# Routed experts of the first layer: fixed places per expert, with choice, scatter and shared experts in one stage

### Which function is being tuned?

```python
def _L0_ffn_ref(x, Wg, W1, W2, W3, Ws1, Ws2, Ws3):
    TOP_K, CAP_FACTOR = 4, 4
    xf = x.reshape(T, D)
    scores = jax.nn.softmax(xf @ Wg, axis=-1)
    weights, indices = jax.lax.top_k(scores, TOP_K)
    ...
    C = CAP_FACTOR * P // E
    y = jnp.zeros_like(xf)
    for e in range(E):
        pos = jnp.nonzero(pair_expert == e, size=C, fill_value=P)[0]
        ...
        xg = xf[tok]
        out = swiglu(xg, W1[e], W2[e], W3[e]) * w[:, None]
        y = y.at[tok].add(out)
    z = swiglu(xf, Ws1, Ws2, Ws3)
    return (y + z).reshape(B, S, D)
...
x = x + _L0_attn_ref(_layernorm(x, axis=-1), ...)
x = x + _L0_xattn_ref(_layernorm(x, axis=-1), ctx_1024, ctx_1024, ...)
x = x + _L0_ffn_ref(_layernorm(x, axis=-1), ...)
x = x + _L1_attn_ref(_layernorm(x, axis=-1), L1_attn_A, L1_attn_BC)
...
```

### What does the change do?

`places` gets 2048 fixed rows for each of the 32 experts (65,664 rows where there were 20,608), so a row's place depends only on the tokens up to its own batch. The first three stages become one: for each batch, unrolled, logits, softmax, choice, ranks and places follow each other, between the matmuls of the shared experts, and the batch's 16 scatters are issued as soon as its places stand. The rows and gates have four buffers (one per batch in turn). Logits are computed with the tokens on the partitions. The logits of a batch wait on the batch before; `add`, which adds the shared experts' result of the batch before to `x`, comes ahead of the choice. After the last batch VectorE makes a table that gives each of the 160 tiles its expert and its first row in `places`, and works out where each pair's result will lie in the packed `outputs`. In the last stage SyncE reads the first rows of eight tiles at a time from that table into registers and loads from there; the work on a tile is as before. Clearing takes 64 DMAs of 8 x 128 rows, where it took 23 of 7 x 128. Lines of `normed_and_logits` and the old choice are removed (they are printed above).

```diff
--- before.py
+++ after.py
...
-def normed_and_logits(nc, ctx, name, x, ident, stats, mean, rstd, w_gate, n_exp, xnT, logits, earlier):
...
+        tile_row = k.sb("tile_row", [1, TILES + 2 * UNROLL], I32)
...
+            SLOTS = len(scattered)
+            xg = k2.sb("xg", [P, SLOTS, TB, D + E])
+            xT = k2.sb("xT", [P, 2, DC, S])
...
+                    sp.dma_start(wg[:], w_gate.rearrange("(c p) n -> p c n", p=P)).then_inc(wg_loaded, 16)
                     for n in range(NS):
                         sp.dma_start(sw1[:, n].rearrange("p c n -> p (c n)"), w_in[E + n]).then_inc(loaded, 16)
                         sp.dma_start(sw2[:, n, :], w_out[E + n]).then_inc(loaded, 16)
                         sp.dma_start(w1[:, n:n + 8].rearrange("p e c n -> p e (c n)"), w_in[n:n + 8].rearrange("e p n -> p e n"))\
...
+                    for b in range(B):
+                        pool.wait_ge(placed, b + 1)
                         for j in range(TB):
                             for n in range(TOP):
+                                nc.gpsimd.indirect_dma_start(
+                                    out=places[:, :], out_offset=bass.IndirectOffsetOnAxis(ap=place[:, b * TB + j, n:n + 1], axis=0),
+                                    in_=xg[:, b % SLOTS, j, :], in_offset=None).then_inc(scattered[b % SLOTS], 16)
                     for sem in scattered:
+                        pool.wait_ge(sem, 16 * TOP * TB * B // SLOTS)
...
+                    def logits(b):
+                        pe.wait_ge(xT_ready, b * DC + DC)
+                        if b:
+                            pe.wait_ge(exp_go, b)
+                            pe.wait_ge(ranked, b)
+                        for j in range(TB):
+                            for c in range(DC):
+                                last = nc.tensor.matmul(logit[:, j, :], xT[:, b % 2, c, j * P:(j + 1) * P], wg[:, c, :],
+                                                        start=(c == 0), stop=(c == DC - 1))
+                        last.then_inc(lp_full, 1)
...
+                    def ranking(b):
+                        pe.wait_ge(sel_ready, b + 1)
+                        nc.tensor.matmul(lp[:, TB * E:2 * TB * E], ones[:], before[:, 0:TB, :].rearrange("p j e -> p (j e)"),
+                                         start=True, stop=False)
+                        nc.tensor.matmul(lp[:, TB * E:2 * TB * E], tri[:], chosen[:].rearrange("p j e -> p (j e)"),
+                                         start=False, stop=True).then_inc(rank_full, 1)
...
+                    for b in range(B):
+                        for c in range(DC):
+                            if b + 1 < B:
+                                turn(b + 1, c)
+                            first(b, 0, c)
+                        ranking(b)
+                        for half in range(2):
+                            first(b, 1, half)
+                        if b + 1 < B:
+                            logits(b + 1)
+                        else:
+                            pe.wait_ge(ranked, B)
+                            nc.tensor.matmul(counts, ones[:], before[:, TB, :], start=True, stop=True).then_inc(counted, 1)
+                        second(b)
+                    pe.wait_ge(tabled, 1)
+                    for n in range(4):
+                        last = nc.tensor.transpose(tp[0:1, n * P:(n + 1) * P], table[:, n // 2, n % 2:n % 2 + 1], ident[:])
+                    last.then_inc(table_turned, 1)
...
+                    for b in range(B):
+                        act.wait_ge(exp_go, b + 1)
+                        nc.scalar.activation(gates[:], gates[:], ACT.Exp).then_inc(exp_ready, 1)
+                        if b + 1 < B:
+                            for c in range(DC):
+                                turned(b + 1, c)
                         for n in range(NS):
                             act.wait_ge(h_full, b * NS + n + 1)
                             nc.scalar.activation(act_out[:, n, :], hp[:, n, 0, :], ACT.Silu).then_inc(silu_done, 1)
...
+                    def rows(b):
+                        if b >= SLOTS:
+                            dve.wait_ge(scattered[b % SLOTS], 16 * TOP * TB * (b // SLOTS))
                         for j in range(TB):
                             t = b * TB + j
+                            nc.vector.tensor_scalar(xg[:, b % SLOTS, j, 0:D], x[:, t, :], mean[:, t:t + 1], rstd[:, t:t + 1],
                                                     ALU.subtract, ALU.mult).then_inc(rows_ready, 1)
+                    def exponents(b):
+                        dve.wait_ge(lp_full, b + 1)
+                        chain.link(nc.vector.tensor_reduce(nmax[:], logit, AX.X, ALU.max))
+                        nc.vector.tensor_tensor(gates[:], logit, nmax[:].unsqueeze(2).to_broadcast([P, TB, E]), ALU.subtract)\
+                            .then_inc(exp_go, 1)
+                    def choice(b):
+                        dve.wait_ge(exp_ready, b + 1)
+                        chain.link(nc.vector.tensor_reduce(total[:], gates[:], AX.X, ALU.add))
+                        chain.link(nc.vector.reciprocal(total[:], total[:]))
+                        chain.link(nc.vector.tensor_tensor(gates[:], gates[:], total[:].unsqueeze(2).to_broadcast([P, TB, E]), ALU.mult))
+                        chain.tick(nc.vector.tensor_copy(padded[:, :, 0:E], gates[:]))
+                        for j in range(TB):
+                            nc.vector.max(top[:, j, :], gates[:, j, :]).then_inc(top_done, 1)
+                        chain.tick(nc.vector.tensor_copy(xg[:, b % SLOTS, :, D:D + E], gates[:]))
+                        if b:
+                            chain.tick(nc.vector.tensor_copy(before[:, 0, :], before[:, TB, :]))
+                        chain.wait()
+                        dve.wait_ge(top_done, b * 3 * TB + TB)
+                        chain.link(nc.vector.memset(top[:, :, TOP:8], PAD))
+                        for j in range(TB):
+                            nc.vector.match_replace(left[:, j, :], top[:, j, :], padded[:, j, :], TAKEN).then_inc(top_done, 1)
+                        dve.wait_ge(top_done, b * 3 * TB + 2 * TB)
+                        chain.link(nc.vector.tensor_scalar(chosen[:], left[:, :, 0:E], TAKEN, None, ALU.is_equal))
+                        for j in range(TB):
+                            chain.link(nc.vector.tensor_tensor(before[:, j + 1, :], before[:, j, :], chosen[:, j, :], ALU.add))
+                        dve.sem_inc(sel_ready, 1)
+                    def placing(b):
+                        dve.wait_ge(rank_full, b + 1)
+                        chain.link(nc.vector.scalar_tensor_tensor(chosen[:], ranks, float(CAP), chosen[:], ALU.is_le, ALU.mult))
+                        nc.vector.tensor_tensor(rank[:], ranks, first_place[:], ALU.add).then_inc(ranked, 1)
+                        dve.wait_ge(ranked, b + 1)
+                        chain.link(nc.vector.tensor_tensor(rank[:], rank[:], chosen[:], ALU.mult))
+                        for j in range(TB):
+                            nc.vector.max(top[:, j, :], rank[:, j, :]).then_inc(top_done, 1)
+                        dve.wait_ge(top_done, (b + 1) * 3 * TB)
+                        chain.link(nc.vector.tensor_scalar(none[:], top[:, :, 0:TOP], 0.0, spare[:], ALU.is_equal, ALU.mult))
+                        ts = slice(b * TB, (b + 1) * TB)
+                        chain.link(nc.vector.scalar_tensor_tensor(place_f[:, ts, :], top[:, :, 0:TOP], -1.0, none[:], ALU.add, ALU.add))
+                        nc.vector.tensor_copy(place[:, ts, :], place_f[:, ts, :]).then_inc(placed, 1)
...
+                    def table_of_tiles():
...
+                    def places_of_outputs():
...
+                        chain.link(nc.vector.tensor_tensor(reached[:], flat.unsqueeze(2).to_broadcast(wide),
+                                                           bounds[:].unsqueeze(1).to_broadcast(wide), ALU.is_ge))
+                        chain.link(nc.vector.tensor_tensor(reached[:], reached[:], shift_by[:].unsqueeze(1).to_broadcast(wide), ALU.mult))
+                        chain.link(nc.vector.tensor_reduce(moved[:], reached[:], AX.X, ALU.add))
+                        chain.link(nc.vector.tensor_tensor(moved[:], moved[:], flat, ALU.add))
+                        chain.link(nc.vector.tensor_copy(place_out[:].rearrange("p t n -> p (t n)"), moved[:]))
...
+                    for b in range(B):
+                        exponents(b)
+                        if b:
+                            add(b - 1)
+                        choice(b)
+                        placing(b)
+                        if b + 2 < B:
+                            rows(b + 2)
+                        hiddens(b)
+                    table_of_tiles()
+                    add(B - 1)
+                    places_of_outputs()
+                    dve.wait_ge(table_turned, 1)
```

(184 more changed lines are left out.)

166 lines of the change are left out of this document (18 added, 148 removed).

### What did one profiled run look like?

How to read it: one execution, slowest core, us unless ns; L and a number is a source line. 1 busy time by engine, 2 the same in 40 slices (tenths; PEclk the granted TensorE clock), 3 DMA queues, 4 the chain that set the end, 5 groups by cost and what they waited for, 6 DMA issues and landing times. The chain is left out here.

```text
span 2731.9 us, 39915 instructions
## 1 busy us (share of the span) xinstructions
PE 2298.7 (84%) x12094; PEld 1614.1 (59%) x12095; DVE 1280.7 (47%) x2683; ACT 836.0 (31%) x1893; POOL 864.1 (32%) x1107
## 2 busy tenths in 40 slices
PE   6998855356799955688888888899989999999998
PEld 3454832134577742233333333555579999999998
DVE  5554145632344447577677765379412222222222
ACT  2222201010344421455555565321212211222221
POOL 2000000277100034644445111122235555454444
PEclk9999657677899986899999999899999999999999
DMA  9200110443455554543344220410037777777775
GB/s 338 91 0 20 46 27 1 171 166 117 135 157 157 157 153 102 113 104 77 68 97 95 78 71 2 172 31 21 18 117 250 246 243 240 240 247 248 249 246 170
DMA packets 200482, 360.75 MB, mean 132 GB/s; under 512 B 29302, under 2 KB 178271, under 8 KB 192200
## 3 DMA queue, kind: packets, MB, share of 16 engines
q1 hardware_dynamic: 160456, 299.94, 32.4%
q0 software_dynamic: 39936, 59.70, 10.7%
HBM read 261.83 MB, written 97.13 MB: 131 GB/s over the span
## 5 line engine op out<-in xcount | busy, mean ns | idle before, releaser
L2545 PE MATMUL me_hp<-me_xgT,me_w 128*128 128x160 f32 x3072 | 440.1, 300 | 0.7 <-DVE me_xgT L2587 0.6
L2545 PEld LDWEIGHTS me_hp<-me_xgT,me_w 128*128 128x128 f32 x3072 | 424.3, 191 | 1.9 <-DVE me_xgT L2587 0.7
L1349 DVE TENSOR_REDUCE hd_nmax<-hd_wide 128x2 f32<-128x1024 f32 x256 | 307.6, 1219 | 128.9 <-PE hd_wide L1094 128.3
L1278 ACT ACTIVATE hd_prob<-hd_slim 128x512 f32<-128x512 f32 x512 | 276.2, 602 | 190.0 <-PE hd_slim L1105 189.5
L2601 DVE TENSOR_TENSOR me_hid<-me_act_out,me_hp 128x160 f32<-128x160 f32 x384 | 123.2, 321 | 372.0 <-ACT me_act_out L2573 372.0
L1105 PE MATMUL hd_slim<-hd_q_stack,hd_k_stack 100*128 100x512 bf16 x512 | 199.7, 393 | 43.9 <-ACT hd_prob L1278 33.4
L2554 PE MATMUL me_op<-me_hid,me_w 128*128 128x160 f32 x1536 | 235.9, 303 | 0.0
L1094 PE MATMUL hd_wide<-hd_k_stack,hd_q_stack 97*128 97x512 bf16 x512 | 201.4, 398 | 28.5 <-DVE hd_rest L1343 15.8
L2573 ACT ACTIVATE me_act_out<-me_hp 128x160 f32<-128x160 f32 x384 | 116.4, 303 | 347.3 <-PE me_hp L2545 347.3
L2554 PEld LDWEIGHTS me_op<-me_hid,me_w 128*128 128x128 f32 x1536 | 213.7, 190 | 2.6
L1978 PE MATMUL mr_e_hp<-mr_w,mr_e_xtT 128*128 x640 | 167.7, 385 | 0.8 <-issue 0.8
(11 more groups left out here) (377 smaller groups left out, 3708.4 us busy)
## 6 DMA issues: line engine op xcount, KB each, us to landing
me_w<-in_L_ffn_w_exp SPq DMA_DIRECT2D x64, 2304.0 KB, 9.1
places<-z_zero SPq DMA_DIRECT2D x23, 1008.0 KB, 11.1
mr_e_xt<-places SPq DMA_DIRECT2D x160, 144.0 KB, 2.2
outputs<-mr_e_y SPq DMA_DIRECT2D x160, 128.0 KB, 1.7
part_rows<-hd_parts SPq DMA_DIRECT2D x48, 256.0 KB, 2.4
hd_k_stack<-part_rows SPq DMA_DIRECT2D x192, 64.0 KB, 2.3
hd_q_stack<-part_rows SPq DMA_DIRECT2D x192, 64.0 KB, 2.3
mr_w<-in_L_ffn_w_in SPq DMA_DIRECT2D x4, 2048.0 KB, 18.3
```

Of the source, the lines that this page charges most:

```text
L1278: nc.scalar.activation(prob[:, u, :], slim[:, slim_slot(bt, item), :], ACT.Exp, scale=D ** -0.5)\
L1349: nc.vector.tensor_reduce(nmax[:, g % 2, n // 2, c:c + 2], wide[:, at], AX.X, ALU.max, negate=True)\
L2545: last = nc.tensor.matmul(hp[:, f % 3, half * CAP:(half + 1) * CAP], w1[:, sl, c, cols], xgT[:, sl, c, :], start=(c == 0), stop=(c == DC - 1))
```

### How long did it take before?

| what | value |
|---|---|
| time, median of 3 runs | 2734.38 us (2733.97 to 2742.96) |
| the profiled execution's own time | 2733.67 us |
| its span in the trace | 2731.9 us |
| granted TensorE clock, mean | 0.92 of full speed |
| PE busy | 2298.7 us (84%) |
| DVE / ACT / POOL busy | 1280.7 / 836.0 / 864.1 us |
| moved by DMA | 360.75 MB |

### Faster or slower?

Change in run time: -3.1%.

The changed kernel takes 2652.23 us (median of 8 runs, 2647.60 to 2659.60) where the kernel before takes 2734.80 (8 runs): a ratio of 0.9693, 95% interval 0.9676 to 0.9710. The profiled execution has a span of 2651.6 us, 80.3 less than before.

What follows compares the result with a forecast made beforehand. The prediction took GpSimd's 128 scatters to bound the stage before the experts' first load. First load near 606 instead of 697 gains 91, less 9 for disturbance: 2734 - 82 = 2652 us, range 2636 to 2684.

Steps and rivals of the forecast that it cites:

- the 9 us that the forecast took off for disturbance: Row of scatters: 9 us off the 91 us gain, for scatters slowed or kept waiting by busier VectorE and TensorE.
- The mechanism: Routed block before the experts' first load: first scatter needs only the first batch, starts near 439 us instead of 514.7.
- GpSimd stays the limit: Scatter stage: TensorE 16 to 18 us a batch, VectorE 11 or so plus waits, under GpSimd's 20; 439 + 163 = 602.
- The table and the outputs' places: Behind the last choice: some 25 us of VectorE, hidden mostly behind the last 16 scatters.
- the whole row: GpSimd's 128 scatters: 0.971 us each plus some 0.30 us of issue between, about 163 us at its own pace.
- The bare sum: Up to the experts' first load: 439 + 163 = 602, first load near 606 us instead of 697, a gain of 91.
- Clearing the larger area: SyncE's queue: 64 DMAs take 185 us, from 19.8 to about 205, ahead of the queue's next use at 265.
- the forecast's strongest way to a slower kernel: Clearing at half rate lasts until about 390, holds second block's loads some 125 us: 2777 us; slower at all 0.05.

### Why was the prediction right?

The forecast was 2652 us (2636 to 2684), the measured time 2652.23, 82.6 less than the kernel before. That the two agree within 0.3 us is luck: the eight runs of the changed kernel spread over 12 us, and the 9 us that the forecast took off for disturbance stood for a loss of 11.0, of which 6.7 had the cause forecast. The mechanism was the one forecast.

**The main cause is the early start of the scatters.** The path through this stage is GpSimd's row of 128 scatters, each 0.97 us with 0.30 us of issue between. Before the change the first of them waited until all tokens had been counted and came at 514.7 us; with fixed places it needs only the first batch and came at 440.1. That is 74.6 of the 80.3 us between the two traces. A run in which only a part of this was taken back, the first scatter held until three batches had their places, put the first scatter 28.8 us later behind the start of the stage and the first load of the experts 28.6 us later, and took 2683.9 us. That the joining of three stages into one would have done as well with packed places was not run. An estimate speaks against it: in the order that the joined stage has here, the places of the batches stood 14.6 us apart, so those of the eighth would stand near 542 us (439.8 + 7 x 14.6), later than the 514.7 of the kernel before.

**The step "GpSimd stays the limit" was right.** The forecast gave TensorE 16 to 18 us a batch and VectorE 11 or so, against GpSimd's 20. In the trace the places of the first five batches stood some 14.6 us apart (439.8, 454.5, 468.9, 483.8, 498.1 us), after which VectorE waited for a row buffer. From 440 to 500 us TensorE was busy for 56.5 us and VectorE for 39.0, which is 13.8 and 9.5 a batch. The forecast had worked from a granted clock of 0.76 as in the kernel before; it was 1.00 here, the upper of its two levels, 2.4 GHz. Once the first scatter had started, GpSimd waited for no other engine; from 580 us on it was the only one at work. The table and the outputs' places, forecast at some 25 us of VectorE hidden mostly behind the last 16 scatters, took from 554.5 to 578.4 and were through before those 16 began.

**The second part of the gain was one gap, not the buffer.** The forecast put the whole row at 163 us and gave no reason why it would lose what it had taken beyond that. Before the change the scatters took 178.5 us: 163 of their own and 15.4 in one gap after the first batch. VectorE wrote the next rows only when it had waited for the first hidden tile and made the table of tiles. Its 54.4 us of waiting for the single row buffer looked larger, yet GpSimd's gaps in that time were the usual 0.30 us, and two buffers alone left the gap and the time where they were (ratio 1.0011, 0.9997 to 1.0025). Two buffers with the rows written a batch ahead closed the gap: 2723.8 us, ratio 0.9956 (0.9937 to 0.9975), and a row of 169.0 us. The changed kernel writes rows two batches ahead and makes its table last, so it has no such gap. That the 163 held but for the two scatters below is owed to this order, which the forecast did not name.

**The 9 us for disturbance had nearly the right size, in part for the wrong reason.** The bare sum (first scatter near 439 us, 163 for the row, 4 to the first load) put the first load at 606 us; 9 us were taken off the gain for scatters slowed or kept waiting by busier engines. The first load came at 617.0. Of these 11 us, 6.7 are VectorE holding up GpSimd, as feared, but in two scatters only. These took 4.38 and 4.29 us, each under an operation of 4.56 us on two SBUF inputs; with these operations cut into 16 pieces each, no scatter took above 1.20 us, and the row took 164.6 us, not 170.0; the time, 2651.9 us, could not tell it. The Trainium skill, "SBUF — State Buffer", section "Who interferes with whom", says that such an instruction contends with a GpSimd instruction that reads SBUF; the traces agree, as a scatter's line names `mr_s_place`, a tile in SBUF with the rows' numbers, among what it reads.

Another 2.8 us of the 11 were not foreseen: from the last scatter's end to the first load 6.9 us passed, not 4.1. With the first rows not read into registers it was 6.0, so that took 0.9; the last scatter's bytes moved no later than before, and the other 1.9 us stay open. And 2.2 us come from the block ahead, which ended later. TensorE's granted clock, between its two levels of 1.2 and 2.4 GHz, averaged 0.59 of the upper one there from 320 to 360 us, and 0.66 in the trace before the change. No run shows that the change caused this: in four kernels with the change, alike up to there, that block ended between 417.4 (clock 0.66) and 423.8 us (0.57), in three with the smaller clearing between 416.9 (0.66) and 419.7 (0.58). Against these 11.7 us the first scatter came 1 us sooner behind the norm than estimated (21.0, not 22); the 0.3 left over lie in the row.

**One term was mis-sized without effect.** Clearing the larger area was put at 185 us, scaled from 23 DMAs at 2.52 us. The 64 took 201.65 us to issue, 3.15 each. The forecast had taken the time to issue 23 for the time to move them, while the DMAs moved some 371 GB/s in both kernels (371 and 372 in the window from 40 to 80 us); at that rate the 64 of 1152 KB (of 1024 bytes) are 203 us, an estimate. The row was still issued 43 us ahead of the queue's next use, so the forecast's strongest way to a slower kernel, 2777 us with the queue's later loads held up, did not come about.

### What carries over to other kernels?

When one engine's row of equal operations sets a stage, ask what the first of them needs and give it only that; here, with fixed places in place of packed ones, it need not wait until all tokens are counted. A long wait of another engine for a buffer says nothing until the row itself shows a gap: look at the idle time of the engine that sets the end. Work put beside such a row should be short in each piece when it can hold that engine up.

### What did the runs show of the hardware?

- An operation of VectorE on two SBUF inputs held a scatter of GpSimd until 0.84 us after its own end (4.38 us where 0.97 is usual); a reduction of the same length with one input did not (0.97). In the kernel with packed places and rows a batch ahead, four scatters ended 0.85 us after operations of 1.6 us on two inputs, on one partition. Pieces back to back, 7.45 us for 16, cost a scatter 0.13 us.
- A long row of clearing DMAs took 3.15 us for each 1152 KB (372 GB/s in the window from 80 to 120 us); 23 of 1008 KB had been issued in 2.52 us each, though 371 GB/s moved then too (40 to 80 us): the issue of a short row runs ahead of what it moves.
